# Meta tokens moved by a DMA from slots 32–47 to 48–63, and a first experts' block of 336 columns

## What was changed

A DMA on ScalarE's queue copies the 16 meta rows of x from slots 32 to 47 to slots 48 to 63 when the first attention has been added to tile 0, before the router's statistics read that tile. From there on the meta tokens are read at slot 48 (their keys, values and rotary angles too), and the first experts' block begins at slot 48: 336 columns.

```diff
+META_TO = PRE_OWN
-BLOCKS_1 = (((0, 1, 2), META_AT), ((3, 4), 0))
+BLOCKS_1 = (((0, 1, 2), META_TO), ((3, 4), 0))
...
         for i in range(TILES):
             if i + 2 < TILES:
                 save_qkv(i + 2)
+                if i == 2:
+
+                    act.wait_ge(x_added, 1)
+                    act.dma_start(x_sb[META_TO:META_TO + META, 0, :], x_sb[META_AT:META_AT + META, 0, :]).then_inc(meta_moved, 16)
                 round_pieces(3 + i)
                 exps(i + 1)
...
             if i in (LAST - 2, LAST - 1):
                 dve.wait_ge(x_added, i)
+                if i == LAST - 2:
+
+                    dve.wait_ge(meta_moved, 16)
                 router.dve_statistics(i - (LAST - 2))
...
-        act.copy(keys[j][:, :, 0:META], proj.kT[:, j:j + 1, META_AT:META_AT + META].to_broadcast([P, CHUNKS, META])
+        act.copy(keys[j][:, :, 0:META], proj.kT[:, j:j + 1, META_TO:META_TO + META].to_broadcast([P, CHUNKS, META])
...
-        meta = proj.v[META_AT:META_AT + META, 0].rearrange("p h d -> p (h d)")
+        meta = proj.v[META_TO:META_TO + META, 0].rearrange("p h d -> p (h d)")
...
-    angle = slot_tokens(core).astype(np.float32)[:, None] * freq
+    angle = slot_tokens(core, META_TO).astype(np.float32)[:, None] * freq
```

More of the change, by code:

```diff
@@ L55 @@
 PRE_OWN = META_AT + META
-assert PRE_OWN + SHIFT + WINDOW == HALO and META_AT % GROUP == 0
+META_TO = PRE_OWN
+assert PRE_OWN + SHIFT + WINDOW == HALO and META_AT % GROUP == 0 and META == SHIFT
 SLOTS = HALO + OWN
@@ L508, in attention_a @@
     k_zero = t.sem("k_zero")
+    meta_moved = t.sem("meta_moved")
     router.use(xn, [qkv_ps[:, c, :] for c in range(DC)])
@@ L1962, with slot_tokens @@
 ORDER = PER_CORE + SHARED
-def slot_tokens(core):
+def slot_tokens(core, meta=META_AT):
     start = core % CORES_PER_BATCH * OWN
@@ L1969, in slot_tokens @@
     tokens[0:META_AT] = np.arange(META_AT) + SEQ - META_AT
-    tokens[META_AT:META_AT + META] = np.arange(META)
+    tokens[meta:meta + META] = np.arange(META)
     return tokens
```

## The program it belongs to

```python
x = x + attn_a(layernorm(x))   # 16 heads, groups of 32; the upper 8 heads are shifted by 16 tokens
x = x + ffn(layernorm(x))      # 8 experts, FF 256, each token weighted by a router
x = x + attn_b(layernorm(x))   # a window of 64 tokens, and the 16 first ("meta") tokens of the sequence
x = x + ffn(layernorm(x))      # the same experts and weights
```

## The kernel as it stood

| | us |
|---|---|
| time, median of 2 runs (295.02 to 297.08) | 296.05 |
| the profiled execution's own time | 297.39 |
| span of its slowest core | 295.6 |
| spans of the 8 cores | 291.4 to 295.6 |
| TensorE matmuls busy in the span | 264.3 (89%) |
| VectorE busy | 177.7 (60%) |
| ScalarE busy | 119.3 (40%) |
| GpSimd busy | 88.6 (30%) |

### Its profile

One profiled execution on the slowest core, in us unless ns is written; L12 is line 12 of the kernel. 1 busy time (PEld: TensorE's weight loads), 2 busy tenths in 40 slices (PEclk: granted clock), 3 DMA queues, 4 the chain that ended last, 5 costly groups with the idle time before them and its releaser, 6 DMA issues.

```text
span 295.6 us, 7305 instructions; the slowest of 8 cores (291.4 to 295.6 us)
## 1 busy us (share of the span) xinstructions
PE 264.3 (89%) x2847; PEld 229.6 (78%) x2847; DVE 177.7 (60%) x456; ACT 119.3 (40%) x310; POOL 88.6 (30%) x169
## 2 busy tenths in 40 slices
PE   8789795989999799999999777997898999999992
PEld 3346564869899699999999545776688999999992
DVE  4416527626876364785557679578357665765552
ACT  3447522224333142323435736675442334333330
POOL 1476826106223110510225265364332105000000
PEclk9799977559999799999999897799999999999998
DMA  6995500006000000000002102000000000000001
GB/s 188 278 336 160 187 32 4 4 2 171 0 2 1 0 2 0 2 0 3 0 1 46 28 0 55 0 3 3 2 0 2 0 2 0 19 21 1 2 0 35
DMA packets 8017, 11.80 MB, mean 40 GB/s; under 512 B 1165, under 2 KB 3886, under 8 KB 7984
## 3 DMA queue, kind: packets, MB, share of 16 engines
q1 hardware_dynamic: 7260, 11.22, 12.7%
q10 hardware_dynamic: 724, 0.13, 0.3%
HBM read 9.90 MB, written 0.52 MB: 35 GB/s over the span
## 4 chain that ended last, share of the span: by engine, by line
PE 71%; DVE 14%; issue 5%; ACT 3%; POOL 3%; DMA 2%; DVEq 0%; POOLq 0%; ACTq 0%
PE f_gate_ps L914 15%; PE f_out_ps L914 15%; PE f_up_ps L914 15%; PE aa_qkv_ps L769 5%; PE f_misc_ps L1332 2%; PE at_yT_ps L1790 2%; PE aa_s_ps L784 2%; PE at_pT_ps L1767 2%; DMA keep_x<-in_x 2%; PE aa_att_ps L797 1%; ACT at_probsT L1603 1%; DVE f_up_ps L1093 1%; DVE keep_x L1077 1%; PE aa_att_ps L806 1%; DVE at_neg_max L1661 1%
## 5 line engine op out<-in xcount | busy, mean ns | idle before, releaser
L1019 ACT CAST f_mid_hi<-f_up_ps 128x256 fp32r<-128x256 f32 (+1 forms) x64 | 25.1, 393 | 67.8 <-DVE f_up_ps L1093 67.8
L1093 DVE TENSOR_TENSOR f_up_ps<-f_up_ps,f_silu 128x256 f32<-128x256 f32 (+1 forms) x64 | 29.1, 455 | 32.0 <-PE f_up_ps L914 30.5
L914 PE MATMUL f_out_ps<-keep_w_hi,f_mid_hi 128*128 128x256 f32 x144 | 41.5, 288 | 2.5 <-DVE f_mid_lo L1108 2.0
L1108 DVE TENSOR_TENSOR f_mid_lo<-f_up_ps,f_mid_hi 128x256 fp32r<-128x256 f32 (+1 forms) x64 | 28.7, 448 | 24.5 <-ACT f_mid_hi L1019 24.3
L1014 ACT ACTIVATE f_silu<-f_gate_ps 128x256 f32<-128x256 f32 (+1 forms) x64 | 25.8, 403 | 40.7 <-PE f_gate_ps L914 40.4
L421 POOL TENSOR_TENSOR keep_w_lo<-aa_stage,keep_w_hi 128x512 fp32r<-128x512 f32 x24 | 30.0, 1274 | 39.3 <-ACT keep_w_hi L416 39.3
L914 PE MATMUL f_out_ps<-keep_w_lo,f_mid_hi 128*128 128x256 f32 x144 | 40.7, 283 | 0.0
L914 PE MATMUL f_out_ps<-keep_w_hi,f_mid_lo 128*128 128x256 f32 x144 | 40.4, 280 | 0.0
L1077 DVE SCALAR_TENSOR_TENSOR keep_x<-f_out_ps,keep_w_fin,keep_x 128x256 f32<-128x256 f32 x72 | 33.6, 476 | 2.5 <-issue 1.8
L914 PEld LDWEIGHTS f_out_ps<-keep_w_hi,f_mid_hi 128*128 128x128 f32 x144 | 27.1, 188 | 4.2 <-DVE f_mid_lo L1108 3.9
L914 PEld LDWEIGHTS f_out_ps<-keep_w_hi,f_mid_lo 128*128 128x128 f32 x144 | 27.1, 188 | 0.0
(11 more groups left out here) (216 smaller groups left out, 624.3 us busy)
## 6 DMA issues: line engine op xcount, KB each, us to landing
aa_stage<-in_pieces SPq DMA_DIRECT2D x8, 768.0 KB, 9.0
aa_wa<-in_wa SPq DMA_DIRECT2D x1, 768.0 KB, 7.4
out<-keep_x SPq DMA_DIRECT2D x4, 128.0 KB, 1.9
keep_x<-in_x SPq DMA_DIRECT2D x1, 384.0 KB, 4.6
aa_lowA<-in_lowA SPq DMA_DIRECT2D x1, 384.0 KB, 15.1
aa_lowB<-in_lowB SPq DMA_DIRECT2D x1, 384.0 KB, 14.8
ab_w<-in_wb SPq DMA_DIRECT2D x1, 384.0 KB, 3.6
at_vw<-ab_v SPq DMA_DIRECT2D x4, 96.0 KB, 2.8
```

Source lines behind the costliest of these rows:

```text
L914: ins = pe.matmul(out_ap, a, b, start=(n == 1), stop=(n == 3 * len(pairs)))
L1019: act.copy(mid_hi[s % MIDS][:, cols], up_ps[k][:, cols]).then_inc(hi_done, 1)
L1093: dve.tensor_tensor(up_ps[k][:, cols], up_ps[k][:, cols], silu[k][:, cols], ALU.mult).then_inc(mid_done, 1)
L1108: dve.tensor_tensor(mid_lo[s % MIDS][:, cols], up_ps[k][:, cols], mid_hi[s % MIDS][:, cols].bitcast(F32), ALU.subtract).then_inc(lo_done, 1)
```

## A guess before measuring

The chain of waits was taken to run through TensorE from 62 to 120 us: 1.28 us from columns, some 0.15 us for half-clock groups, less about 0.25 us for gaps, some 1.2 us saved; 294.9 us, between 292.8 and 297.2.

## Measured

Faster: a run takes 0.99% less time than it did.

| | before | after |
|---|---|---|
| median of all runs, us | 297.37 | 294.66 |
| ratio, after to before | | 0.990, 95% interval 0.987 to 0.993 |
| the profiled execution's own time, us | 297.39 | 295.10 |
| span of its slowest core, us | 295.6 | 293.3 |
| spans of the 8 cores, us | 291.4 to 295.6 | 288.8 to 293.3 |

The kernel became faster by 2.1 to 3.8 us; of the median before, 1 − 0.9901 is 2.9 us. That is within 2%, but the interval leaves out a ratio of 1, and 2.9 us is more than twice the 1.2 us that were forecast. In some executions the cores of one die show a lower granted clock than the others; dies with a core at 0.92 or less, and the times of their executions, are left out of all that follows.

The account below looks back on a forecast made before the run.

Parts of the forecast that it names:

- What the columns save in the first block: First experts' block on TensorE: 16 fewer columns save 0.04 us in each of 32 groups, 1.28 us.
- two gaps in which TensorE waits for VectorE: Near 76 and 95 us the chain leaves TensorE for VectorE, whose rows save less; about 0.25 us taken off.
- The first gap: Near 76 us in the first experts' block; one of two gaps for which together about 0.25 us was taken off.
- The transfer: 16 rows of 1 KB issued on ScalarE; lands near 46 us, before VectorE's statistics at 47.29 us; its wait costs nothing.
- What lies behind the first block: Everything after the first experts' block: some 1.2 us of the saving should reach the end.
- where the transfer came late: Transfer lands 3 us or more late, statistics slip, TensorE's clock stays lower longer: about 298 us; slower by over 2%: 2%.
- the second gap of the first block: Near 95 us, chain leaves TensorE for VectorE; one of two gaps for which together about 0.25 us was taken off.

## Looking back

### Why the prediction was right on the sign and short by more than half

**What the columns save in the first block: right, a little too large.** Six gate or up matmuls of 336 columns were to take 0.04 us less than six of 352; they take 0.92 us in place of 0.96 us. The forecast was 1.2 us for the first experts' block, after taking off 0.25 us for two gaps in which TensorE waits for VectorE. The block became 0.9 us shorter (58.1 to 57.2 us, median of the cores). The first gap took some of the missing 0.3 us: it ended 15.9 us after the block's first matmul in place of 16.0 us (slowest core of each), although the eight groups of six ahead of it took 0.22 us less together. The remainder was not taken apart.

**The transfer: right on its landing, not wholly on its price.** It was to be issued behind a save that ends at 43.9 us and to land one microsecond before VectorE's statistics need it. It is issued at 42.9 us, takes 1.8 us and lands more than 2 us early. With the meta tokens moved and the block left at 352 columns, the first block and the second attention took what they took before (58.0 and 54.9 us). Its wait was to cost nothing; the second experts' stage became 0.3 us longer with the move (74.2 us in place of 73.9 us).

**What lies behind the first block: this step failed.** The forecast treated all of it as shifted in time and nothing more: "Some 1.2 us should reach the end". It reckoned with a change of TensorE's clock only where the transfer came late. In fact the second attention became 1.6 us shorter (54.9 to 53.3 us), more than the columns save themselves, and the second experts' stage 0.3 us longer. The sum, −0.9 −1.6 +0.3, is −2.2 us; the measured gain of 2.9 us, with its interval of 2.1 to 3.8 us, is in keeping with that. In the profiled executions the first block also began sooner, at 60.0 us in place of 60.5 us on the mean of the cores; as the cores of one execution are over 4 us apart there, this is not put down to the change.

**The main cause of the measured outcome is therefore the 16 columns, in two ways: 0.9 us less work in the first block, and 1.6 us less time in the second attention, because that stage begins about 1 us sooner against the falls of TensorE's clock.** On the slowest core of each kernel the second attention does the same work at a mean granted clock of 0.94 instead of 0.91; the matmuls that weigh its first values take 1.09 us at full clock and took 1.92 us at half of it. With the columns alone, without the transfer, the stage took 53.4 us. With the whole change and four idle matmuls (on zeros, 0.9 us in all) in front of the second block it took 55.0 us, and the runs were back at 297.5 to 298.1 us, beside 297.7 us for the kernel before on the same chip. With none of the change, and 2.4 us of idle matmuls, it took 53.3 us. So it is neither the meta tokens' place nor a lighter first block but the moment at which the stage begins. The same holds from core to core over these kernels: where the clock first falls less than 7.0 us after the stage's first matmul the stage took 54.8 to 55.2 us in 20 of 22 cores, and where it falls later, or not at all, 50.9 to 53.6 us in 22 of 22. What the 20 have in common, and none of the other 24 has, is that the clock is low until 26.7 to 27.4 us after that matmul; in the others it is full from 25.7 us on at the latest. Why the low stretch ends later there stays open.

The Trainium skill, in "TensorE: Matmul & The Clock Gate", section "What's actually happening", says that what watches TensorE's activity runs freely and does not start anew with a kernel. The trace is in keeping with that and does not prove it: from core to core of the kernel before, the clock's first fall in the second attention comes anywhere from 163.4 to 167.9 us after the span's start, but the stage's own first matmul varies as much (157.1 to 161.3 us).

The sign and the range held because the unforeseen part had the same sign. The predicted time, 294.9 us, is near the measured 294.7 us for a poor reason: the median before rose from 296.05 to 297.37 us with more runs, and this made up for most of the gain that was missing. The profile before had the sign of it: the granted clock showed 77 in the middle of the span, inside the second attention, and a forecast of what a shift does there needed at least a wider range of gains.

### What to carry to other kernels

Where a profile shows the granted clock falling in a later stage with idle time in it, a change of a microsecond ahead of that stage can move it by more than the change itself, either way: here 0.9 us of idle matmuls added to the changed kernel cost about 3 us of a core's mean span (290.1 to 293.3 us), and 2.4 us of them added to the kernel before cost 0.3 us (293.5 to 293.8 us, with an error of 0.6 us). Cut both traces at points that all cores share and compare stage by stage over all cores, before crediting the edited lines with the difference. A gain of this kind belongs to the present timing and not to the edit, so it can vanish with the next change ahead of the stage; a filler of idle matmuls tells the two apart.

### What the runs showed of the hardware

**The clock's falls are not fixed to the program, yet the stages meet them alike.** Against the span's start the fall in the second attention varies by 4.5 us over the cores of the kernel before; against that stage's own first matmul it varies only from 6.2 to 6.9 us. After the change it comes at 7.4 to 7.9 us on five cores and at 14.5 to 14.8 us on three.

**Where the low clock falls counts for more than how long it lasts.** The clock is low for 10.2 us of the second attention both on the slowest core of the kernel before, which takes 54.9 us for it, and on four cores of the change, which take 53.3 to 53.4 us. On the slowest core before, the low stretches lie 6.3 to 9.7 and 20.0 to 26.8 us behind the stage's first matmul; on core 1 of the change they lie at 7.9 to 14.7 and 21.5 to 25.0 us.

**The gap in the first block is of the same kind.** With the meta tokens moved and 352 columns kept, two cores held the full clock through the second gap of the first block, near 95 us of the slowest core's span, and their first block took 56.2 us; the median of the eight is 58.0 us.

**The move showed up 200 us later.** The second experts' stage took 74.2 us on all 24 cores of the three kernels that have the move of the meta tokens, and 73.9 to 74.0 us on all 24 of those that have not. It is one place: VectorE starts one multiplication later. Its timeline before and after (the idle time before the row in brackets):

```profile
257.01 0.43 DVE L1093 TENSOR_TENSOR f_up_ps<-f_up_ps,f_silu 128x256 f32<-128x256 f32 x1 [0.16 <-PE f_up_ps L914]
```

```profile
254.76 0.43 DVE L1102 TENSOR_TENSOR f_up_ps<-f_up_ps,f_silu 128x256 f32<-128x256 f32 x1 [0.51 <-PE f_up_ps L923]
```

The chain of waits has TensorE's last row in front of it end 0.10 us ahead of VectorE's start before, and 0.44 us ahead of it after. What holds VectorE for the extra 0.35 us was not tried, nor which part of the move (the transfer, its wait, the other slot) brings it.
